# Gated MLP joined with causal attention and experts in one stage, its matmuls as a block at each slot's end

**Profile.** The page is one execution under the profiler, slowest core; times in us unless marked ns, Lnnn a source line. Parts: engine busy times, 40 slices in busy tenths (PEclk is TensorE's granted clock), DMA queues, the critical chain, the costliest instruction groups (busy, mean ns, idle before and its releaser), DMA issues. The chain is left out here.

```text
span 2585.6 us, 43950 instructions
## 1 busy us (share of the span) xinstructions
PE 2467.1 (95%) x17032; PEld 1232.9 (48%) x17032; DVE 1777.1 (69%) x3003; ACT 1598.2 (62%) x2964; POOL 313.2 (12%) x498
## 2 busy tenths in 40 slices
PE   5999999999999999999999999999999998988886
PEld 2444444444444444444444445454554546766765
DVE  5889888888888898888889522322322326777775
ACT  1788888888888888888888832232232224656553
POOL 0100100101101001001000000100100002233231
PEclk6999999999999999999999999999999999999998
DMA  6221211302211212113010101000000000000000
GB/s 179 70 70 42 88 39 33 105 22 49 89 34 38 88 48 91 40 33 105 23 37 11 30 28 38 25 13 25 25 13 12 1 0 1 1 12 14 9 9 25
DMA packets 54287, 104.32 MB, mean 40 GB/s; under 512 B 8208, under 2 KB 29872, under 8 KB 51888
## 3 DMA queue, kind: packets, MB, share of 16 engines
q1 hardware_dynamic: 54080, 101.52, 13.6%
HBM read 56.90 MB, written 43.55 MB: 39 GB/s over the span
## 5 line engine op out<-in xcount | busy, mean ns | idle before, releaser
L413 ACT ACTIVATE prob<-pair 128x512 f32<-128x512 f32 x2048 | 1111.3, 595 | 233.6 <-PE pair L484 196.6
L323 DVE TENSOR_REDUCE blk_max<-pair 128x2 f32<-128x1024 f32 x512 | 626.1, 1223 | 169.0 <-PE pair L474 152.7
L497 PE MATMUL pair<-prob,v_pad 128*32 128x256 f32 x8192 | 656.8, 392 | 6.6 <-ACT prob L413 0.6
L326 DVE TENSOR_REDUCE blk_max<-pair 128x16 f32<-128x1024 f32 x512 | 621.5, 1214 | 0.0
L474 PE MATMUL pair<-k_stack,q_stack 34*128 34x512 f32 x2048 | 519.8, 464 | 24.0 <-DMA q_stack<-z_scr 12.5
L484 PE MATMUL pair<-q_stack,k_stack 34*128 34x512 f32 x2048 | 531.1, 454 | 0.2
L484 PEld LDWEIGHTS pair<-q_stack,k_stack 34*128 34x128 f32 x2048 | 240.4, 185 | 262.8 <-ACT prob L413 214.6
L474 PEld LDWEIGHTS pair<-k_stack,q_stack 34*128 34x128 f32 x2048 | 208.9, 187 | 258.3 <-issue 174.8
L497 PEld LDWEIGHTS pair<-prob,v_pad 128*32 128x32 f32 x8192 | 161.4, 108 | 303.9 <-issue 160.6
L842 DVE SCALAR_TENSOR_TENSOR gated<-pair,w_s,silu 128x512 f32<-128x512 f32 x64 | 48.1, 751 | 353.7 <-ACT silu L893 261.3
L885 ACT ACTIVATE hid<-pair,w_g 128x512 f32<-128x512 f32 x128 | 88.0, 687 | 306.1 <-PE pair L938 305.9
(11 more groups left out here) (170 smaller groups left out, 2103.0 us busy)
## 6 DMA issues: line engine op xcount, KB each, us to landing
q_stack<-q_scr SPq DMA_DIRECT2D x64, 256.0 KB
k_stack<-k_scr SPq DMA_DIRECT2D x64, 256.0 KB
q_scr<-X SPq DMA_DIRECT2D x7, 2048.0 KB, 6.9
k_scr<-X SPq DMA_DIRECT2D x14, 1024.0 KB, 10.7
X<-in_xT SPq DMA_DIRECT2D x8, 512.0 KB, 5.2
o_scr<-oT SPq DMA_DIRECT2D x256, 16.0 KB
inv<-r_scr SPq DMA_DIRECT2D x16, 256.0 KB, 3.2
o_in<-o_scr SPq DMA_DIRECT2D x16, 256.0 KB, 3.7
```

Of the source, the lines that this page charges most:

```text
L323: dve.tensor_reduce(blk_max[:, u % 2, heads, q, 0], max_ps[half][:, :].rearrange("p (e k) -> p e k", e=2), AX_X, ALU.max).then_inc(max_tak ...
L326: dve.tensor_reduce(blk_max[:, u % 2, heads, q, 1:NBLK], max_ps[half][:, :].rearrange("p (e n k) -> p e n k", e=2, k=KBLK), AX_X, ALU.max) ...
L413: act.activation(prob[:, tile % 2, h, :], ring[bank_of(("s", tile * G + h))][:, :], ACT.Exp, scale=SCALE0).then_inc(exp_done, 1)
L497: mm = pe.matmul(acc[32 * h:32 * h + 32, cols], v_pad[g % 2][:, tile, h, :], prob[:, tile % 2, h, cols], start=(tile == 0 and half == 0), ...
```

**Timings so far.**

| | us |
|---|---|
| median of 3 runs | 2584.22 |
| lowest, highest | 2583.03, 2596.8 |
| the profiled execution | 2587.38 |
| its span (first to last instruction) | 2585.6 |

**Computes.**

```
x = LN(x + heads(x))     # 16-head attention, blockwise softmax of 64 keys
x = LN(x + mlp(x))       # h = silu(x w1 s1) * (x w2 s2)            128 -> 512
                         # h = gelu(h h1 g1); h = gelu(h h2 g2)     512 -> 512 -> 512
                         # h w3 s3                                  512 -> 128
x = LN(x + causal(x))    # softmax(x qk x^T / sqrt(128), causal) (x ov), within a batch
x = LN(x + experts(x))   # xn = LN(x) gamma + beta, xu = xn / |xn|
                         # logits = xu mu_unit (256 slots: 16 experts of 16)
                         # dispatch = softmax over tokens, combine = softmax over slots
                         # slots = dispatch^T xn; gelu(slots w1 + b1) w2 + b2; combine it
```

**Patch.** Banks (class Banks): each fill has a cycle of banks, and waits for the fill before it in the same bank. While a stage has an MLP, the MLP's fills (gates, hidden, projection, turn of x1, down) cycle through banks 0 and 1, all others through 2 and 3:

```
-        self.index = {name: k for k, name in enumerate(names)}
+        for name, cycle in fills:
+            n = turns.get(cycle, 0)
+            if name[0] == "col" and name[3] == 0:
+                n += n % 2
+            bank = cycle[n % len(cycle)]
...
+        big, cycle = (0, 1), (2, 3) if is_batch(m) else (2, 3, 0, 1)
```

```
                 if j < 4:
-                    mm = pe.matmul(dst, w[j // 2][:, :], xt[:, c * CH:(c + 1) * CH], start=True, stop=True)
+                    for _ in range(4 if n == 1 and j == 0 else 1):
+                        mm = pe.matmul(dst, w[j // 2][:, :], xt[:, c * CH:(c + 1) * CH], start=True, stop=True)
```

More of the change, by code:

```diff
@@ L729, in turn_x1 @@
         mm.then_inc(self.x1_turned, 1)
[L732 to L771, removed]
@@ L1045, in causal_and_experts, with mlp_causal_experts @@
+def mlp_causal_experts(nc, ident, W, X, out, pairs, front, den):
     with ExitStack() as ctx:
@@ L1509, in _, with gates, hidden @@
         @block.tensor
         def _(pe):
+            def gates(c, n):
+                if c > 0:
+                    banks.wait_released(pe, ("x1T", c))
+                for o, w in enumerate((w1, w2)):
+                    name = ("g", c, n, o)
+                    pe.matmul(banks.take(pe, name), w[:, n * P:(n + 1) * P], x1T[:, :], start=True,
+                              stop=True).then_inc(banks.full(name), 1)
+            def hidden(c, n):
+                name, m = ("h", c, n), n % MC
+                w, src = (h1, gated) if n < MC else (h2, hid1)
+                bank = banks.take(pe, name)
+                for i in range(MC):
+                    if m == 0:
+                        banks.wait_released(pe, ("g", c, i, 1) if n < MC else ("h", c, i))
+                    mm = pe.matmul(bank, w[:, i, m * P:(m + 1) * P], src[:, i, :], start=(i == 0), stop=(i == MC - 1))
+                mm.then_inc(banks.full(name), 1)
@@ new lines, in downward @@
+            def downward(c):
+                name = ("down", c)
+                bank = banks.take(pe, name)
+                for i in range(MC):
+                    banks.wait_released(pe, ("h", c, MC + i))
+                for j in range(QT):
+                    for i in range(MC):
+                        mm = pe.matmul(bank[:, j * D:(j + 1) * D], hid2[:, i, j * P:(j + 1) * P], w3[:, i, :],
+                                       start=(i == 0), stop=(i == MC - 1))
+                mm.then_inc(banks.full(name), 1)
@@ L1511, in turn, with project @@
+            def project(c):
+                name = ("proj", c)
+                pe.wait_ge(front.oT_done, c + 1)
+                bank = banks.take(pe, name)
+                for j in range(QT):
+                    mm = pe.matmul(bank[:, j * D:(j + 1) * D], front.oT[:, j * P:(j + 1) * P], front.wo[:, :], start=True, stop=True)
+                mm.then_inc(banks.full(name), 1)
             def turn(name, src):
-                bank = ring.take(pe, name)
+                bank = banks.take(pe, name)
@@ L1560, in row_logits @@
                     pe.wait_ge(mu_step, 8)
-                ring.wait_released(pe, ("xT", f, q // 2))
-                bank = ring.take(pe, name)
+                banks.wait_released(pe, ("xT", f, q // 2))
+                bank = banks.take(pe, name)
                 for j in range(2):
@@ L1566, in row_logits @@
                                    start=True, stop=True)
-                mm.then_inc(ring.full(name), 1)
+                mm.then_inc(banks.full(name), 1)
             def col_logits(f, h):
@@ L1668, in _ @@
                             row_logits(f, q)
+                    if i == 7 and is_batch(f):
+                        for q in range(2, 4):
+                            turn_comb(f, q)
                     if is_batch(k):
```

782 lines of the change are left out of this document (419 added, 363 removed).

**Estimate beforehand.** TensorE was taken as the bound of both merged stages; some 55 us to win. From 1492.9 us the stages summed to 1210 us against 1092.7, 117 more, so the median of 2584.2 becomes 2702 us, range 2630 to 2765.

**Effect.** The kernel now needs 4.4% more time.

The changed kernel takes 2701.1 us (median of ten, 2696.2 to 2702.5), the kernel before, run beside it, 2587.9 (median of ten). The kernel before scatters from 2583 to 2709, which no profile here explains, and the ratio is made without its disturbed runs. The ratio is 1.0437, with a 95% interval of 1.0424 to 1.0451: slower by 4.4%. The forecast was 2702.

The account below looks back on a forecast made before the run.

Parts of the forecast that it names:

- s = -1: First stage of the merged program, MLP alone: two chunks, first pieces, waits and low clock, 86.7 us.
- s = 2 to 6: The five full stages, with MLP, causal part, tokens and experts of different batches: 149.8 us each.
- x2: Slots 1 and 5: TensorE's turn of the normalized token piece waits for VectorE's back_norm, 2.2 and 2.3 us.
- The GELU ahead of down: Slots 3 and 7: down matmuls wait for the last hidden matmul's GELU and its table load, 1.8 us each.
- The slot copy: Slot 3: the experts' matmul waits for this copy, behind front_norm (1.98 us) on VectorE, 2.6 us.
- The combine's bank: Slot 5: the combine waits for a bank that row exps free late, 1.4 us.
- The matmuls: TensorE's arithmetic in a full stage stays unchanged: 78.4 us for two MLP chunks plus 45.5 for the rest.
- The clock: Half clock behind waits beyond 2.5 us, in slots 3 and 6: 3.5 us a full stage, bounds 0 and 12.
- The repeat: Three more projection matmuls in batch 1's first piece, at half clock: 0 us, between +6.2 and -5.
- Half hidden: Rival: early norms and table loads and no clock drop save about 9 us a stage, 2640 us; chance 0.13.
- Doubled switches: Rival: each ScalarE table switch on the path costs 1.4 us more at four places a stage, 2738 us; chance 0.08.
- Gaps filled: Rival: queues run ahead so TensorE finds all ready, merge wins 55 us and adds some 10, 2540 us; chance 0.05.

Follow-up runs that it names:

- eight: Changed kernel with the fills of five, down matmuls moved a slot later, some GELUs and exponentials earlier on ScalarE, s = 7 pieces later: 2562.8 us, 0.9893 of the kernel before.
- one: Changed kernel with the first hidden matmul of slots 1 and 5 moved ahead of the turn of x2, TensorE's order only: 2664.0 us.
- four: Changed kernel with a hidden matmul, its GELU and the projection put between the two pairs of column logits in slot 6: 2670.6 us.
- three: Changed kernel with slot 3's last hidden matmul ahead of the experts' matmul and its GELU ahead of the experts' GELUs: 2677.2 us.
- five: Changed kernel with the three fills of one, three and four together: 2611.7 us, 1.0089 of the kernel before.
- seven: Changed kernel with a rectifier in place of SiLU and all GELUs, so one table load instead of 139: 2680.5 us in one run.
- two: Changed kernel with slot 3's last hidden matmul moved ahead of the experts' matmul, its GELU left in place: 2718.6 us in one run.

**Why the prediction came so near, and which steps failed.**

The time was hit, the sign and the mechanism with it: the merge can win little, and the waits that stand ahead of the block eat it up. That it was hit to within 1 us is luck: several terms were wrong, and their errors cancelled.

| part | predicted us | measured us |
|---|---|---|
| s = -1 | 86.7 | 91.6 |
| s = 0 | 115.2 | 115.9 |
| s = 1 | 132.8 | 135.1 |
| s = 2 to 6 | 749.0 | 738.3 |
| s = 7 to the end | 126.4 | 126.6 |
| sum | 1210 | 1207.5 |

A full stage was predicted at 123.9 of matmuls + 22.4 of waits + 3.5 of clock = 149.8 us. It came out at 127.5 + 16.6 + 3.5 = 147.7: the waits had been put 5.8 too high, the matmuls 3.6 too low.

**The waits of a full stage** were put at 22.4 us and are 16.5 in the lists. Right in place and nearly in size: x2 twice (2.2 and 2.3 predicted, 1.95 and 2.05), column exponentials (3.05; 2.86), x-unit (1.85; 1.62), SiLU (1.9; 1.58). Too large:
- *The GELU ahead of down*, 1.8 twice, took 0.43 to 1.0. The step that failed is the inference from the earlier trace rows that the load waits for the matmul where its activation has a single wait, and goes ahead where it has several. The two are the wrong way round. The GELU at 1858.35 is the first of its layer, and has two waits in the program of the kernel before; `wait` leaves out one for 0, so that of chunk 0 has one:

```
            def gelu(c, n, dst, scale, m):
                act.wait_ge(hid_done, c * (2 * MC) + (n + 1))
                act.activation(dst[:, m, :], ring[n % 4], ACT.Gelu, scale=scale[:, m:m + 1]).then_inc(gelu_done, 1)
...
                        if m == 0:
                            wait(act, hid_done, c * (2 * MC))
                        gelu(c, m, hid1, scales["g1"], m)
```

  The trace shows what the second wait does. It makes a waiting instruction of its own (L884, twice a chunk from chunk 1 on, none in chunk 0), which is for the GELU's own matmul and stands ahead of the load. In chunk 0, with one wait, the load went ahead at once, and the GELU waited with its table loaded:

```profile
L884 ACTq EVENT_SEMAPHORE  x30: 17/17/17, 1544.4 to 2108.4; - x30
```

```profile
1501.57 1.28 ACT L885 ACT_TABLE_LOAD   x1
1505.16 0.69 ACT L885 ACTIVATE hid<-pair,w_g 128x512 f32<-128x512 f32 x1 [2.30 <-PE pair L938]
```

  The exponential at 2332.87, the prediction's case of several waits, has one in the trace, and its load went ahead too. Two rows of ScalarE after the change, slot 7, then the GELU loads by line, first after, then before (count | busy us, mean ns | idle before):

```profile
2124.57 1.28 ACT L1360 ACT_TABLE_LOAD   x1
...
2126.34 0.69 ACT L1360 ACTIVATE hid<-pair,w_g 128x512 f32<-128x512 f32 x1 [0.48 <-PE pair L1526]
```

```profile
L1360 ACT ACT_TABLE_LOAD x59 | 75.7, 1283 | 3.1 <-ACT dispT L1423 1.7
```

```profile
L885 ACT ACT_TABLE_LOAD x16 | 20.5, 1283 | 53.1 <-PE pair L938 53.1
```

  Before, 15 of the 16 loads waited for the matmul, 53.1 / 15 = 3.5 us each. After, the 59 loads idled for 3.1 us in all, none of it for a matmul: the GELU ahead of down has one wait, and where a GELU has two, the one written last, right ahead of the activation, is for an older matmul that is long done. The alternatives named in the prediction, 1.4 and 0.5, were nearer. That the order of the two waits decides is read from the programs and these loads; no run changes it alone.
- *The slot copy*, 2.6, took 1.77. VectorE does its four tiles of front_norm in 1.11 us there, not in the 1.98 of the earlier trace rows; that difference of 0.87 is the whole miss. The row was of the MLP stage, where front_norm ran beside GpSimd's addition of the bias (L686). One of its four tiles then took 1.20 to 1.29 us instead of 0.34 and ended 0.08 us after that addition did, in all 14 chunks where the two met; in the two where they did not, the four tiles took 1.11. After the change they never met in front_norm, and it took 1.11 or 1.12 in all 16. So four tiles of one shape should have been priced at 1.12, as back_norm's row had it, and the excess asked for its cause. GpSimd's timeline before, at the longer row, and VectorE's after:

```profile
1865.98 1.26 POOL L686 TENSOR_TENSOR xb<-x_in,w_bias 128x512 f32<-128x512 f32 x1
```

```profile
2181.95 1.11 DVE L576 TENSOR_SCALAR x<-pre,moments_front,rstd_front 128x128 f32<-128x128 f32 x4
2183.27 0.42 DVE L1213 COPY slotT<-pair 128x256 f32<-128x256 f32 x1 [0.21 <-DVE x L576]
```

- *The combine's bank*, 1.4, took 1.0 in four stages and did not show in the fifth; the dispatch turns 0.3 for 0.6.

**The matmuls** were put at 123.9 us a full stage (78.4 + 45.5) and take 127.5 without the half clock. In eight, with its waits gone, they take 126.5. The step that failed is that the MLP's matmuls would keep their 39.2 us a chunk. With two banks for the gates a pair can only start when SiLU and the product have freed the banks of the last, and the gaps are too small for the list of waits. (That is read from the trace; no run gives the gates more banks.) The gates of one chunk take 8.01 us in a row of sixteen records (2134.70 above), where in the kernel before eight take 3.60:

```profile
1772.76 3.60 PE L922 MATMUL pair<-x1T,w_w 128*128 128x512 f32 x8
```

From start to start of the next instruction that is 7.84 against 2 x 3.44 = 6.88 us, so 1.0 a chunk and 1.9 a stage of the missing 3.6. The prediction had put 0.3 and 0.6 for "the pairs behind" among the waits. The other 1.7 are spread in parts of some tenths over many lines.

**The clock.** Two falls a stage, 3.5 us, were predicted; there were nine in five stages, and the granted clock of the windows gives (1 - clock) x length = 1.5, 4.5, 4.4, 1.5 and 4.4 us, 3.3 in the mean (3.5 without the rounding of the clock to two places). The size is right, the place is not: the prediction took the fall to need more than 2.13 us of waiting and so put it in slots 3 and 6. It came most often behind 1.95 us in slot 1, and in slot 6 after 2.86 us only three times of five. A wait of about 2 us can bring it or not, so a count from the length of the wait alone is a guess. Experiments one and four show that the fall is gone where the wait is gone, and one and three that it can then come more often behind the waits that are left: ten and fifteen times for nine. Only with all the long waits gone, in five, is it gone.

**s = -1** came out 4.9 us longer. The gates of two chunks have 2 us of that, the wait for x2 0.8 more than predicted (2.85), and the half clock took 1.6 us in the first 7.4 (0.78 in the window at 1492.61 above) and 1.8 in the last 44 (0.96 there), 3.4 where 2 were put. These sum to 4.2; the rest is not accounted for.

**The repeat** was put at 0, and head attention ended 0.27 us sooner. **The table loads** were forecast at nine a chunk, and came so: the full stages have 18, the first of them 17. TensorE was expected to be 85% busy and is 88 to 90%, by the 5.8 us of waits that did not come and the 3.6 of matmuls that did.

**The rivals.** Half hidden (2640) had two of its three conditions met, the load ahead of the wait and the fast front_norm, and still did not come, because what these gave, 0.83 and about 2.2 us a stage, was taken back by the 3.6 of the matmuls, and the third, a clock that doesn't fall, failed. Doubled switches (2738) is refuted by seven: with the loads gone SiLU's wait of 1.58 was gone and the down matmuls' in slot 3 went from 1.0 to 0.43, together some 2.1 us a stage, less than two loads of 1.28, where doubled switches would have cost 2.56 each at four places. On the same thing the page "ScalarE: Activation LUTs" of the Trainium skill, section "What ACT_TABLE_LOAD costs", counts 1380 ns of drain beside the load: in the rows of two above the GELU starts 1.29 us after its load (2198.87 and 2200.16), and no drain is to be seen. Gaps filled (2540) did not come, as no queue ran ahead by itself; eight, which fills the gaps by its order, reaches 2563, 23 short of it, of which 13 are the 2.6 us that the matmuls of its full stages take beyond the predicted 123.9. The page "Perfetto Trace Analysis", section "Optimization Strategy", of the Trainium skill says that interleaving regimes may improve a kernel; here the same two regimes gave +4.4% in blocks at the slot's end and -1.1% when the block was cut and laid in front of each late operand.

**What to carry to other kernels.**

When two stages are merged, price each place where the in-order queue reaches an instruction before its operand is there, and ask whether the filler stands ahead of it or behind it: behind, it hides nothing, and with both stages bound by the same engine the merge can only win the gaps. Ask who needs the filler's result, and how soon: the last hidden matmul, moved without its activation, lost 18 us where the pair won 24, while the second one, whose activation is read later, won 37 by itself. Before a row's wait is made a rule, look in the program which waits stand ahead of that very instruction, and before a row's duration is carried over, look what ran beside it. And a buffer ring cut from four to two can cost even where no wait is listed: compare the length of a row of merged instructions with that of the same work before.

**What the runs showed of the hardware.**

- A table load waited with its GELU's matmul in 15 of 16 cases before (3.5 us each), where a second wait made an instruction of its own ahead of the load. With a single wait the load went ahead each time, once before and 32 times after, and the GELU waited with its table loaded.
- A 128x128 normalization step on VectorE took 1.20 to 1.29 us instead of 0.34 when it began during GpSimd's 1.26 us addition (L686), in 14 of 14 cases before, and ended 0.08 us after it.
- The granted clock fell to 0.50 behind idle times of 1.95 and 2.05 us in five of ten cases, behind 1.7 us once in five, and behind 2.86 us in three of five; the same program had one to three falls in stages that are otherwise alike. In the kernel before, 2.13 us had left it up. With the waits of slots 1 and 5 covered it fell ten times in five stages instead of nine, with all the long waits covered, in five and in eight, never.
- Three more 128x512 matmuls (six records) at 61.69 us, and the clock was at 1.00 eight us sooner, in a stretch that is otherwise made largely of 34-row and 32-column matmuls.
- Seven differs from the changed kernel in nothing but the functions, its three longest waits are equal to within 0.1 us, and 138 loads of 1283 ns fewer won 21 us: 18 of them in a full stage hide for the most part where ScalarE is busy for 69 of 148 us.
